# Scores of 8-wide heads on row tiles of 32 contraction rows, without masked copies of k

**Profile.** The page is one execution under the profiler, slowest core; times in us unless marked ns, Lnnn a source line. Parts: engine busy times, 40 slices in busy tenths (PEclk is TensorE's granted clock), DMA queues, the critical chain, the costliest instruction groups (busy, mean ns, idle before and its releaser), DMA issues.

```text
span 160.7 us, 2797 instructions; the slowest of 8 cores (159.2 to 160.7 us)
## 1 busy us (share of the span) xinstructions
PE 142.6 (89%) x959; PEld 88.0 (55%) x959; DVE 116.7 (73%) x304; ACT 92.2 (57%) x221; POOL 65.0 (40%) x115
## 2 busy tenths in 40 slices
PE   6589997999999989999949995999999898989880
PEld 2156666677666654464436483687776545446230
DVE  5784967648855549788996979787996606875992
ACT  8244296768866753361543483887885693445330
POOL 7412046495535751303862433042370220189600
PEclk9977999999999996999996599999999999999999
DMA  6710000000000000000000000000000000000011
GB/s 106 235 49 0 0 0 4 2 0 8 0 0 0 4 0 0 0 4 0 0 2 0 0 0 0 4 0 0 6 0 0 0 4 0 2 0 4 2 30 33
DMA packets 1678, 2.01 MB, mean 13 GB/s; under 512 B 128, under 2 KB 1280, under 8 KB 1664
## 3 DMA queue, kind: packets, MB, share of 16 engines
q1 hardware_dynamic: 1664, 1.83, 4.5%
HBM read 1.57 MB, written 0.26 MB: 11 GB/s over the span
## 4 chain that ended last, share of the span: by engine, by line
PE 64%; DVE 17%; ACT 9%; issue 4%; DMA 3%; POOL 1%; SPq 1%; DVEq 0%
PE ps L223 9%; PE ps L362 8%; PE ps L413 7%; PE ps L394 6%; PE ps L375 5%; DVE rmax L570 4%; DMA const_in<-const 3%; PE ps L737 3%; ACT probs L495 2%; PE ps L391 2%; PE ps L767 2%; PE ps L335 2%; PE ps L331 2%; PE ps L332 2%; PE ps L390 2%
## 5 line engine op out<-in xcount | busy, mean ns | idle before, releaser
L570 DVE TENSOR_REDUCE rmax<-ps 128x2 f32<-128x512 f32 (+1 forms) x56 | 36.6, 687 | 10.4 <-PE ps L366 5.1
L495 ACT ACTIVATE probs<-ps 128x384 f32<-128x384 f32 (+1 forms) x64 | 33.3, 542 | 14.6 <-PE ps L391 7.5
L223 PE MATMUL ps<-zeros_h 128*128 128x512 bf16 x103 | 34.1, 440 | 1.4 <-POOL zeros_h L156 1.4
L647 POOL TENSOR_TENSOR km<-qk,const_in 96x512 fp32r<-96x512 f32 (+1 forms) x13 | 16.0, 1234 | 35.1 <-DVE qk L551 18.2
L362 PE MATMUL ps<-km,qk 96*128 96x512 f32 x56 | 23.3, 469 | 1.7 <-DVE qk L551 1.5
L257 POOL TENSOR_TENSOR rstd<-veps,minus_half 128x2 f32<-128x2 f32 x8 | 5.8, 722 | 35.2 <-DVE veps L252 35.1
L413 PE MATMUL ps<-probs,vx 128*32 128x256 f32 (+1 forms) x256 | 17.8, 358 | 0.0
L223 PEld LDWEIGHTS ps<-zeros_h 128*128 128x128 bf16 x103 | 9.4, 111 | 10.4 <-issue 5.9
L394 PE MATMUL ps<-qk,km 128*128 128x256 f32 x64 | 13.8, 313 | 0.7 <-ACT probs L495 0.7
L656 POOL TENSOR_SCALAR_AFFINE_SELECT probs<-probs 128x256 f32<-128x256 f32 x30 | 11.4, 406 | 6.5 <-ACT probs L495 6.4
L394 PEld LDWEIGHTS ps<-qk,km 128*128 128x128 f32 x64 | 10.3, 192 | 6.0 <-ACT probs L495 2.3
(11 more groups left out here) (147 smaller groups left out, 282.8 us busy)
## 6 DMA issues: line engine op xcount, KB each, us to landing
wf_in<-weights_f SPq DMA_DIRECT2D x1, 436.0 KB, 6.3
wb_in<-weights_b SPq DMA_DIRECT2D x1, 389.0 KB, 6.8
X<-x_in SPq DMA_DIRECT2D x2, 128.0 KB, 3.9
wa_in<-weights_a SPq DMA_DIRECT2D x1, 256.0 KB, 4.6
y_out<-X SPq DMA_DIRECT2D x2, 128.0 KB, 1.9
const_in<-const SPq DMA_DIRECT2D x1, 194.5 KB, 4.7
```

Of the source, the lines that this page charges most:

```text
L223: nc.tensor.matmul(S["ps"][0:rows, bank, :], S["zeros_h"][:, 0:rows], S["zeros_h"][:], start=True, stop=True)
L495: act.activation(probs[:, u % 2, i, 0:cols], ST[i % 2][:, 0:cols], ACT.Exp, scale=scale).then_inc(S["ex"], 1)
L570: dve.reduce_max(rmax[:, u % 2, t, heads], MX[n % 3][:, 0:cols].rearrange("p (i k) -> p i k", k=keys), AX).then_inc(S["red"], 1)
L647: pool.tensor_tensor(km[0:SL, g, 0:n, :], qk[0:SL, g, 1, :].bitcast(F32).unsqueeze(1).broadcast_to([SL, n, T]), S["const"]["head_rows"][0: ...
```

**Old kernel.**

| what | value |
|---|---|
| time, median of 3 runs | 163.0 us (162.81 to 163.29) |
| span of the profiled execution, slowest core | 160.7 us |
| spans of all eight cores | 159.2 to 160.7 us |
| TensorE busy | 142.6 us, 89% |
| VectorE busy | 116.7 us, 73% |
| ScalarE busy | 92.2 us, 57% |
| GpSimd busy | 65.0 us, 40% |
| TensorE's share of the chain that ended last | 64% |
| groups of the first attention stage, about | 19 to 57 us |
| groups of the second attention stage, about | 99 to 131 us |

**Computes.**

```python
def attn_a(x, w_qkv, w_out):                       # 16 heads of 8
    q, k, v = split_heads(einsum('btc,fc->btf', x, w_qkv))
    att = where(causal, einsum('bhqd,bhkd->bhqk', q, k) * scale, -inf)
    y = einsum('bhqk,bhkd->bhqd', softmax(att), v)
    return einsum('btc,fc->btf', merge_heads(y), w_out)

def attn_b(x, gamma, beta, W_qkv, b_qkv, W_proj, b_proj):
    q, k, v = split_heads((layernorm(x) * gamma + beta) @ W_qkv + b_qkv)
    s = einsum('bhqd,bhkd->bhqk', q, k) * scale
    p = exp(s - max(s)); p = p / maximum(sum(p), 1e-12)
    return merge_heads(einsum('bhqk,bhkd->bhqd', p, v)) @ W_proj + b_proj

x = x + attn_a(layernorm(x), ...)                  # x: (16, 256, 128) f32
x = x + ffn(layernorm(x), ...)                     # 3 cycles of a small gated network
x = x + attn_b(layernorm(x), ...)
x = x + ffn(layernorm(x), ...)
```

**Patch.** Each head now has a strip of 32 partitions: three slots of 8 rows (high, high, low) and a fourth slot whose first row carries the maximum. q and k of a group fill 128 rows. The score matmuls and those for the maxima contract over one strip, so no masked copy of k is made, and the matmuls of two different heads, one for scores and one for maxima, are issued alternately. The maxima are brought to the rows of q by adding a transposed product to a copy of q in PSUM, which VectorE copies out as `qm`. High and low parts are parted over all 128 rows, in the first stage by ScalarE and VectorE, in the second by ScalarE and GpSimd. The reductions are one per head, of 384 columns in the first stage and 512 in the second. The order of instructions is new on all engines; the filler matmuls within the first groups are gone. The diff, cut to its core:

```diff
+ROWS = 32
+MAX_ROW = 3 * DH
+LOW_SLOT = (2, 1)
+RING = HG + 1
...
+def head(i):
+    return slice(ROWS * i, ROWS * (i + 1))
...
+    def score_part(B, g, i, c):
+        s, q = ST[i % 2], qm[head(i), u % 2, :]
+        k = qk[head(i), g, 1, c * P:(c + 1) * P]
         if causal(B):
+            if c:
+                return pe.matmul(s[:, T:3 * P], k, q[:, P:T], start=True, stop=True)
+            return pe.matmul(s[:, 0:T], k, q, start=False, stop=True, skip_group_check=True)
+        return pe.matmul(s[:, c * T:(c + 1) * T], k, q, start=True, stop=True)
...
+    def maximum_part(B, g, i, t):
+        m, q = ring(RING * u + i), qk[head(i), g, 0, t * P:(t + 1) * P]
         if causal(B):
+            return pe.matmul(m[:, t * P:(2 * t + 1) * P], q, qk[head(i), g, 1, 0:(t + 1) * P], start=(t == 0), stop=True,
                              skip_group_check=True)
+        return pe.matmul(m[:, t * T:(t + 1) * T], q, qk[head(i), g, 1, :], start=True, stop=True)
...
+    def scores_and_max(s, m):
+        score_waits(*s)
+        maximum_waits(*m)
+        score_part(*s, 1)
+        maximum_part(*m, 0)
+        score_part(*s, 0).then_inc(S["st"], 1)
+        last = maximum_part(*m, 1)
+        if causal(m[0]):
+            last = maximum_masked(*m)
         last.then_inc(S["mx"], 1)
...
     def turn_max(B, g):
-        for t in range(2):
-            last = pe.matmul(TR[SL:P, t * P:(t + 1) * P], mw[:, u % 2, t, :], ident, start=True, stop=True)
+        bank = ring(RING * u + HG)
+        pe.matmul(bank[:, 0:T], S["ident_r"][:], qk[:, g, 0, :], start=True, stop=True)
+        for t in range(2):
+            last = pe.matmul(bank[:, t * P:(t + 1) * P], mw[:, u % 2, t, :], S["ident_r"][:], start=False, stop=True,
+                             skip_group_check=True)
...
-    def mask_k_act(B, g):
...
-    def max_row(B, g):
...
+    def keep_low(B, g, banks=(GEN, GEN)):
...
+                last = act.activation(hm[:, u % 2, n, :], part, ACT.Copy, scale=low)
...
+    def evacuate(B, g):
...
+            last = act.activation(full[:, u % 2, n, :], GEN[:, n * T:(n + 1) * T], ACT.Identity,
+                                  bias=S["wb"]["bqk"][:, G * n + g:G * n + g + 1])
...
+    def split(B, g, banks=(GEN, GEN)):
...
+            dve.tensor_tensor(qk[:, g, :, :].rearrange("p n t -> p (n t)"), banks[0][:, 0:2 * T],
+                              hm[:, u % 2].rearrange("p n t -> p (n t)").bitcast(F32), ALU.subtract).then_inc(S["split_dve"], 1)
...
-    def mask_k_dve(B, g):
...
+    def maxima(B, g, i):
...
+        if causal(B):
+            out, scored = rmax[:, u % 2, i, :], m[:, 0:3 * P].rearrange("p (n k) -> p n k", k=P)
+        else:
+            out, scored = mw[:, u % 2, :, ROWS * i + MAX_ROW], m.rearrange("p (t k) -> p t k", t=2)
+        dve.tensor_reduce(out, scored, AX, ALU.max, negate=True).then_inc(S["red"], 1)
...
+    def with_max(B, g):
...
+        dve.tensor_copy(qm[:, u % 2, :], ring(RING * u + HG)[:, 0:T]).then_inc(S["red"], 1)
...
-    def mask_k_pool(B, g):
...
+    def split_pool(B, g):
...
+        pool.tensor_tensor(hp[:, u % 2], full[:, u % 2], low_rows, ALU.mult).then_inc(S["low_pool"], 1)
...
+        pool.tensor_tensor(qk[:, g], full[:, u % 2], hp[:, u % 2].bitcast(F32), ALU.subtract).then_inc(S["split_pool"], 1)
...
         def unit(p, u):
...
             if n1:
                 att.turn_max(*n1)
...
+            next_scores((B, g, 2), after[0])
+            if back:
+                att.times_v(*back, 0)
...
+            next_scores((B, g, 3), after[1])
+            if back:
+                att.times_v(*back, 1)
...
+            next_scores(n1 and (*n1, 0), after[2])
+            if n4:
+                att.make_qk(*n4)
...
+            next_scores(n1 and (*n1, 1), after[3])
```

More of the change, by code:

```diff
@@ L157, in clear @@
         q.memset(S["minus_half"][:], -0.5)
-        q.memset(S["max_row"][:], 0.0).then_inc(S["zeroed"], 1)
-        pool.wait_ge(S["zeroed"], 1)
[L160 to L164, removed]
+        for w in ("wqkha", "wqkla"):
+            for n in range(2):
+                last = q.memset(all_slots(S[w][:, n])[:, :, 3, :].bitcast(F32), 0.0)
+        last.then_inc(S["padded"], 1)
+        q.memset(S["mw"][:].bitcast(F32), 0.0)
+        q.memset(S["vx"][:], 0.0).then_inc(S["zeroed"], 1)
+        pool.wait_ge(S["zeroed"], 1)
         for w in range(2):
@@ L168, in clear, with clear_b @@
         last.then_inc(S["wv_ones"], 1)
[L170 to L178, removed]
+    def clear_b():
+        q = nc.gpsimd
+        for w in ("wqkhb", "wqklb"):
+            for n in range(2):
+                last = q.memset(all_slots(S[w][:, n])[:, :, 3, :].bitcast(F32), 0.0)
+        last.then_inc(S["padded"], 1)
     def high_parts(ph):
@@ L225, in load_and_prepare @@
     step.keep_busy = keep_busy
-    step.load, step.clear, step.max_rows = load, clear, max_rows
+    step.load, step.clear, step.clear_b = load, clear, clear_b
     step.high_parts, step.high_parts_dve, step.low_parts = high_parts, high_parts_dve, low_parts
@@ L291, in causal, with by_pool, wait_split, wait_taken @@
         return B < NB
-    def pool_heads(B):
-        return 2 if causal(B) else 3
+    def by_pool(u):
+        return u >= UNITS + 2
+    def wait_split(eng, u):
+        if by_pool(u):
+            eng.wait_ge(S["split_pool"], u - UNITS - 1)
+        else:
+            eng.wait_ge(S["split_dve"], u + 1)
+    def wait_taken(eng, u):
+        if by_pool(u):
+            eng.wait_ge(S["evacuated"], u - UNITS - 1)
+        else:
+            eng.wait_ge(S["split_dve"], u + 1)
+    def ring(n):
+        return MX[n % 3]
+    step.wait_split = wait_split
     def turn_x(B, bank=TAIL):
@@ L349, in scores_for_max, with score_waits @@
[L349 to L357, removed]
+    def score_waits(B, g, i):
+        pe, u = nc.tensor, G * B + g
+        if i == 0:
+            pe.wait_ge(S["red"], RING * u + RING)
+        if i == 1 and u % UNITS == 0:
+            wait_split(pe, u + 1)
+        wait(pe, S["ex"], HG * u + i - 1)
@@ L368, in scores_for_max, with scores @@
+    def scores(B, g, i):
+        score_waits(B, g, i)
+        score_part(B, g, i, 1)
+        score_part(B, g, i, 0).then_inc(S["st"], 1)
+    def scores_and_max(s, m):
[7 more added lines that the diff above has]
+            last = maximum_masked(*m)
         last.then_inc(S["mx"], 1)
@@ L371, in turn_max, with times_v @@
         pe, u = nc.tensor, G * B + g
-        pe.wait_ge(S["mr"], u + 1)
-        wait(pe, S["mrow"], u)
+        if causal(B):
+            pe.wait_ge(S["mr"], u + 1)
+        pe.wait_ge(S["red"], RING * u + HG)
+        bank = ring(RING * u + HG)
+        pe.matmul(bank[:, 0:T], S["ident_r"][:], qk[:, g, 0, :], start=True, stop=True)
         for t in range(2):
-            last = pe.matmul(TR[SL:P, t * P:(t + 1) * P], mw[:, u % 2, t, :], ident, start=True, stop=True)
+            last = pe.matmul(bank[:, t * P:(t + 1) * P], mw[:, u % 2, t, :], S["ident_r"][:], start=False, stop=True,
+                             skip_group_check=True)
         last.then_inc(S["mt"], 1)
[L378 to L397, removed]
+    def times_v(B, g, c):
         pe, u, b = nc.tensor, G * B + g, B % NB
-        if g == 0:
+        if g == 0 and c == 0:
             wait(pe, S["osb"], B)
@@ L408, in times_v @@
         w, n = g % 2, g // 2
[L409 to L416, removed]
+        for i in range(HG):
+            skip = P if causal(B) and c else 0
+            col = (n * HG + i) * VB + 16 * w
+            last = pe.matmul(O[32 * i:32 * i + 32, n * T + skip:(n + 1) * T], vx[:, b, c, col:col + 32],
+                             probs[:, u % 2, i, c * T:(c + 1) * T - skip], start=(g == 0 and c == 0),
+                             stop=(g == G - 1 and c == 1), skip_group_check=True)
+        if c == 1:
+            last.then_inc(S["pv"], 1)
     def turn_o(B):
@@ L445, in attention_steps @@
     step.turn_x, step.make_v, step.make_qk, step.scores_for_max, step.turn_max = turn_x, make_v, make_qk, scores_for_max, turn_max
-    step.scores, step.times_v, step.turn_o, step.turn_y, step.project = scores, times_v, turn_o, turn_y, project
+    step.scores_and_max, step.scores, step.times_v, step.turn_o, step.turn_y, step.project = scores_and_max, scores, times_v, turn_o, turn_y, project
     def copy_xh(B, bank=TAIL):
@@ L488, in exponentials @@
+    def evacuate(B, g):
+        act, u = nc.scalar, G * B + g
+        act.wait_ge(S["gen"], 2 * u + 2)
+        if by_pool(u - 2):
+            wait_split(act, u - 2)
+        for n in (1, 0):
+            last = act.activation(full[:, u % 2, n, :], GEN[:, n * T:(n + 1) * T], ACT.Identity,
+                                  bias=S["wb"]["bqk"][:, G * n + g:G * n + g + 1])
+        last.then_inc(S["evacuated"], 1)
     def exponentials(B, g, i):
@@ new lines, in split @@
+    def split(B, g, banks=(GEN, GEN)):
+        dve, u = nc.vector, G * B + g
+        wait_unit_read(dve, u)
+        if causal(B) and banks[0] is banks[1]:
```

(269 more changed lines are left out.)

285 lines of the change are left out of this document (90 added, 195 removed).

**Predicted.** TensorE was taken to bound both attention stages; partial overlap of matmuls, mostly eaten by changes of tile shape, was to save 0.15 us per group, 2.5 us in all, giving 160.5 us, range 154 to 168.

**Effect.** The edit cost 39.0% of the run time.

The changed kernel takes 226.9 us (225.18 to 227.22) against 163.1 us: a ratio of 1.390 (95% interval 1.385 to 1.394), 63.9 us more. Some executions on all eight cores take longer, with one die's cores at a lower clock; medians and ranges in this text hold them too, the ratios leave them out. Its profiled execution has a span of 225.3 us where before had 160.7. TensorE is busy for 189.2 us instead of 142.6, while VectorE (113.3 instead of 116.7 us) and ScalarE (78.6 instead of 92.2 us) do less than before.

A forecast was written before the change was run, and what follows sets the result against it.

The forecast's parts named there:

- its rival: Both attention stages: row tiles' weight loads queue, shape changes drain the array; group grows about 0.4 us, 169 us; slower 0.41.
- pairs overlap partly: Score and maximum matmuls on two row tiles: 1.9 us per group falls to about 0.95 if overlap is full; partial expected.
- a change of tile shape costs up to 0.2 us: TensorE in each group: about eight or ten changes where there were two, an estimated 0.8 to 1.2 us more.
- the maxima's transpose saves perhaps another 0.3 us: Turning of the maxima on TensorE in each group: the new way saves perhaps 0.3 us.
- a group gets 0.15 us shorter than its 4.45: Attention groups of four heads: partial overlap, mostly eaten by shape changes, leaves 0.15 us less per group, 2.5 us in all.
- VectorE as the next limit: Second attention stage: four reductions take 2.7 us, with other work about 3.8, so a group falls to 3.9 at best.

**Why the prediction was wrong.**

The prediction was 160.5 us in a range of 154 to 168, with 169 us as the strongest way to slower. The kernel took 226.9 us.

**Main cause of the outcome, not in the prediction: the granted TensorE clock.** All terms of its sum, and of its rival too, were priced at the full clock, because the kernel before had 1.00 in both attention stages. The changed kernel had 0.50 in them, so its work on TensorE there took about twice as long: a projection matmul of 256 columns 0.21 instead of 0.12 us. With the same instructions in the same order, but all 128 rows contracted instead of one head's 32, the kernel had 1.00 in both stages and took 188.9 us, a ratio of 1.147 to before. About 40 of the 63.9 us are thus those of the 32-row matmuls, net of what the overlap of pairs gives; the other 24 are those of the new order. From the other side, the old kernel in its old order, with its score and maximum matmuls cut to 32 rows, rose from 163.5 to 203.6 us (one run). Idle time did not do it: on its slowest core the cut old kernel was at half clock while TensorE was busy for 55.85 of 56 us. The Trainium skill, "TensorE: Matmul & The Clock Gate", section "Why this matters for your kernels", ties throughput drops in a kernel to idle gaps between bursts of matmuls; by that rule the old order on 32 rows should have kept its clock, and here the measurement decides.

What it is in the narrow matmuls stays open, as both comparisons alter two things together: the number of rows, and how often the tile shape changes. Unused rows alone do not explain it: with 64 rows per matmul, and so all 128 in use by two matmuls side by side, the changed kernel took 215.7 us, and seven of its eight cores were still at 0.50 or 0.51 from 28 to 88 us. Changes of shape did not hold the clock at half by themselves either: with two filler matmuls through the whole array put ahead of each pair of heads, and all the changes in place, there were stretches of over 20 us at 1.00.

**That pairs overlap partly** was too careful. A pair is one head's score matmuls with another head's maximum matmuls. They overlap fully: two maximum matmuls beside two score matmuls add 0.00 us at half clock, and at the full clock too in the groups with fillers, though not in the kernel's first two pairs. The rival, that the weight loads of row tiles run one after another and bring 169 us, was therefore not what made the kernel slower.

**That a change of tile shape costs up to 0.2 us, eight or ten of them in a group where there were two**, was right in mechanism and about right in size. With two filler matmuls through the whole array ahead of each pair, so at the full clock and on row tiles, the first matmul of a pair took 0.25 us where one with all rows, behind others of its shape, took 0.06, and the causal mask's matmul behind the pair 0.22 instead of 0.12. Joining two stretches of column-tiled products with v in a group into one shortened the group by 0.30 us. Less the fillers' own time, a group (four heads of one batch) on row tiles took 5.6 us in the first stage at the full clock, against 5.8 with all rows: overlap and changes of shape nearly cancel. The Trainium skill, "TensorEngine Tiling (Array Packing)", section "Tiling Modes", states that "Changing tiling mode (not just tile) drains the TensorE", and the trace of the kernel before agrees: a score matmul of 128 columns took 0.26 us behind column-tiled products and 0.06 behind others.

**That the maxima's transpose saves perhaps another 0.3 us** failed. Turning the maxima of a group took 0.34 us of TensorE's chain before (0.23 and 0.11). The new way adds them to a copy of q, and the matmul that makes the copy is itself work: 0.39 and 0.17 us at the full clock, 0.22 us more instead of 0.3 less.

**That a group gets 0.15 us shorter than its 4.45** failed at the full clock as well (5.5 us in the second stage with all rows), mostly for a wait that the prediction put at nothing. The new order turns the maxima of a group directly behind the matmul whose maximum is still to be reduced, so TensorE waits for VectorE in each group: in the first stage 0.57 us for the reduction, 0.18 for spreading the maximum and the passing on, 0.84 in all. With all rows, moving the turning one pair later cut these waits from 11.8 to 2.9 us and the time from 188.9 to 180.2 us, and joining the two stretches of products with v took it to 173.2.

**What is left** between 173.2 and 163.4 us was not tried alone. An estimate from the traces: 3.2 us of waits ahead of the turning remain, and the dearer turning is 0.22 us in each of sixteen groups, 3.5 us. Besides, the maxima of the first stage are twelve small matmuls per group (two of a head and its mask) where there were six, and stretches of half clock remain between the stages.

**VectorE as the next limit** was never reached in the changed kernel: it was busy 40% of the first half-clock stretch.

**What to carry to other kernels.**

Before narrowing the contraction of matmuls that fill a stage, ask what the granted clock will be, not only how the matmuls overlap: stages that were at 1.00 with 96 and 128 rows fell to 0.50 with 32, TensorE being busy 87 to 88% of them, and at most a quarter of a microsecond per pair of heads (0.42 against 0.66 us) cannot pay for that. When parts of different tile shape are interleaved, count the changes of shape at 0.1 to 0.2 us each and put pieces of one shape together. And where the order of an engine is rewritten, look for each instruction that reads what another engine derives from the instruction just before it.

**What the runs showed of the hardware.**

A busy TensorE can be at half clock. The old order on 32 rows was busy for 55.85 of 56 us at 0.50 on its slowest core, though for 16 us of the second stage it had 1.00; the new order on 128 rows was busy for 16.57 of 20 us at 1.00. Two filler matmuls of 512 columns through the whole array ahead of each pair of the changed kernel brought 1.00 back in 28 to 54 and 156 to 180 us, and 0.50 remained in 58 to 88 us (slowest core). With 64 rows per matmul, seven of eight cores were at 0.50 or 0.51 from 28 to 88 us, although the two tiles of a pair together use all 128 rows.

Row tiles overlap in two ways. In the changed kernel's first two pairs, at full clock, the matmuls of different tiles start one after another. These are TensorE's instructions of the first, in order of time, with start and length; L383 and L384 are one head's scores, L400 the other head's maxima:

```profile
20.42 0.32 PE L383 MATMUL ps<-qm,qk 32*128 32x128 f32 x1 [0.52 <-DVE qm L636]
20.58 0.27 PE L400 MATMUL ps<-qk 32*128 32x128 f32 x1
20.70 0.33 PE L384 MATMUL ps<-qm,qk 32*128 32x256 f32 x1
20.86 0.28 PE L400 MATMUL ps<-qk 32*128 32x256 f32 x1
```

Later, there at half clock and with fillers also at the full clock, both tiles' matmuls start within 0.01 us of each other and the second adds 0.00 us. What makes the first pairs different stays open.
